# Relative-position tiles read from turned queries, and two taps on TensorE in every pooled unit

## The chip, the core and the metric

One core of a Trainium2 chip runs the whole program. TensorE multiplies matrices, VectorE and ScalarE work on elements, GpSimd (POOL) adds and issues transfers, SyncE (SP) issues transfers; 16 DMA engines carry them. The metric is the device time of one execution in microseconds (us), lower is better.

## What is computed

A feature map of 32x32 positions and 384 channels goes through four residual blocks, each behind a group normalisation: attention with pooled queries, keys and values and relative positions (layer 0), a mixture of experts (layer 1), attention with relative positions (layer 2), plain attention (layer 3). There are 12 heads of 32 channels. What the change touches, cut from the reference:

```python
q = layer_norm(dwconv3x3(q, w_pool_q), g_q, b_q)   # layer 0; k and v alike
...
rel_h = jnp.einsum('bhwc,hkc->bhwk', r_q, Rh)
rel_w = jnp.einsum('bhwc,wkc->bhwk', r_q, Rw)
attn = attn + rel_h[:, :, :, :, None] + rel_w[:, :, :, None, :]
attn = softmax(attn)
```

`Rw` differs with the column w of a query, `Rh` with its row h. So for `rel_w` all queries of one column meet one table, for `rel_h` all queries of one row.

## The kernel before

Channels lie on the 128 partitions, in three groups of four heads; the 1024 positions lie along the free axis, row by row. Five programs, one per engine, run side by side; each is written out in order by hand, and semaphores tie them together. A wait on one engine holds back everything that is queued behind it there.

**Halves.** Queries and keys are split into two fp16 halves, a high one (`high`, ScalarE, copy to fp16) and a low one (`low`, VectorE, the difference). In layers 0 and 2 the queries' halves lie in `q16`, three groups of 1024 halfwords each, and stay there for the relative tiles.

**The pooled stage of layer 0** (`pooled_qkv` on four engines) goes through nine units, (q, v, k) times three groups. For unit u TensorE projects unit u+1 into banks 0 and 1, transposes an older value unit, adds the last taps of the 3x3 filter as f32 matmuls (`pe_taps`, as many as `PE_TAPS_OF_UNIT[u]` says), averages squares for the variance (`variance`, of unit u-1), works on relative tiles, and centres the taps that VectorE has summed. VectorE does the other taps (L1348, L1350), one pass of 1024 columns each, and between them the `post` pass of unit u-2 (L1332) and its low half (L1319). ScalarE pads (L1072), copies values (L1116), takes the logarithm and exponential for the deviation of unit u-1 (L1081, L1084), drains relative tiles (L1159), squares (L1127), shifts (L1093) and makes the high half (L1104).

**Relative tiles.** There are 16 in layer 0 and 16 in layer 2: eight of kind 0 (columns, `rel_w`) and eight of kind 1 (rows, `rel_h`). A tile holds four positions and takes 12 matmuls of 96 columns (four positions, three products of halves), the table's slice as weights, the queries as moving operand. A matmul of kind 1 reads 32 neighbouring halfwords per group and fills 96 neighbouring words of a bank; one of kind 0 reads every 32nd halfword and fills every fourth word:

```python
if kind == 0:
    o = rel_src(kind, bank)[:, :, :, p]
...
q = q[:, :, :, pos] if kind == 0 else q[:, :, pos, :]
```

ScalarE drains a tile into a high half (L1159), VectorE takes the low half (L1463). In layer 0 units 4, 5 and 6 carry 4, 6 and 6 tiles (`REL_STEPS`), in banks 0 to 3; in layer 2 all 16 stand between the queries' and the keys' projections (`relative`).

**Placements.** When eight tiles of a kind are ready, SP places their high halves (`place_rel`, four transfers of 192 KB) and POOL their low halves. The halves of queries and keys are placed by `place` (transfers of 64 KB, eight per unit on SP, four on POOL). All transfers of one queue are issued in the order of the code. Before its first maxima tile in layer 2, TensorE waits for both kinds' high halves and the first key unit's (`plain_qkv`, `maxima`), before attention for all of them.

Of the kernel before, what the change touches and what calls it, by code (L numbers as in the profile page):

```python
# [30 lines left out]
F32 = mybir.dt.float32  # L31
# [26 lines left out]
PE_TAPS_OF_UNIT = (2, 2, 2, 2, 1, 0, 0, 2, 2)  # L58
# [21 lines left out]
def build(nc, x_in, params_in, wqkv_in, wproj_in, vbias_in, rel_in, fc1_in, fc2_in, fc2b_in,  # L80
          router_in, ident_in, ident16_in, center_in, average_in, same_group_in, onehot_in,
          expert_in, out):
    with ExitStack() as ctx:
# [16 lines left out]
        wproj_memory = sb("wproj", [P, PAD * PAD])  # L100
        taps_memory = sb("taps_memory", [P, 2, PE_TAPS, P])
# [37 lines left out]
        def piece(memory, i, skip=0):  # L139
# [8 lines left out]
        arena16 = arena[:, :].bitcast(F16)  # L148
        q16 = {0: [piece(ka_memory, a, GH * TOK) for a in range(2)], 2: [piece(qfull16, a) for a in range(2)]}
# [10 lines left out]
                for m in (wproj_memory[:, :], ka_memory[:, GH * TOK + 2 * CH * TOK:].bitcast(F32))]  # L160
# [4 lines left out]
        def slot(m):  # L165
# [12 lines left out]
        pe_taps = [vbias[:, 0:PE_TAPS * P].rearrange("p (i n) -> p i n", n=P),  # L178
                   taps_memory[:, 0, :, :], taps_memory[:, 1, :, :]]
# [81 lines left out]
        rel_done = sem("rel_done")  # L261
# [54 lines left out]
        REL_STEPS = {4: range(0, 4), 5: range(4, 10), 6: range(10, 16)}  # L316
# [22 lines left out]
        REL_TILES = 2 * SIDE // 4  # L339

# [48 lines left out]
        def _(sp):  # L389
# [41 lines left out]
            def place_rel_high(l):  # L431
                for kind in range(2):
                    sp.wait_ge(L[l]["rel_hi"], (kind + 1) * SIDE // 4)
                    place_rel(sp, l, kind, 0)
# [60 lines left out]
            load_proj(2, 1)  # L495
            for n, (t, g) in enumerate(PLAIN_UNITS[2]):
                if n == CH:
                    place_rel_high(2)
                place_high(2, t, g, n)
            sp.wait_ge(L[2]["prep_read"], PREP_TILES[2])  # L500
# [18 lines left out]
        def _(pool):  # L519
# [34 lines left out]
            def place_rel_low(l):  # L554
                for kind in range(2):

                    pool.wait_ge(L[l]["prep_read"], REL_AT[l] + (kind + 1) * SIDE // 4)
                    place_rel(pool, l, kind, 1)
# [26 lines left out]
        def _(pe):  # L585
# [31 lines left out]
            def pooled_qkv():  # L617
# [25 lines left out]
                for u in range(units + 2):  # L643
# [37 lines left out]
                    for n in rel_tiles(u):  # L681
                        if n == 0:
                            pe.wait_ge(lay["table_lo"], 1)
                            pe.wait_ge(lay["lo"], CH)
# [110 lines left out]
            def relative_tile(l, m, bank):  # L795

                kind, i = m // (SIDE // 4), m % (SIDE // 4)
                for p in range(4):
# [4 lines left out]
                    for a, b in PRODUCTS:  # L803
                        q = q16[l][b].rearrange("p g (h w) -> p g h w", w=SIDE)
                        q = q[:, :, :, pos] if kind == 0 else q[:, :, pos, :]
# [4 lines left out]
            def relative(l):  # L810
# [3 lines left out]
                for m in range(REL_TILES):  # L814
                    n = REL_AT[l] + m
                    pe.wait_ge(lay["prep_read"], max(n - 5, NHALF * CH))
# [210 lines left out]
        def _(act):  # L1027
# [31 lines left out]

            def pooled_qkv():  # L1060
# [50 lines left out]
                for u in range(units + 2):  # L1111
                    if u + 1 < units:
                        pad(u + 1)
                    if u >= 2 and POOL_UNITS[u - 2][0] == 2:
                        act.wait_ge(lay["vt_full"], values_before(u - 1))
                        nc.scalar.activation(values[:, POOL_UNITS[u - 2][1], :, :], banks[:, 2:4, :], ACT.Copy)\  # L1116
                            .then_inc(lay["vt_read"], 1)
                    if 1 <= u <= units:
# [11 lines left out]
                    if 1 <= u <= units and POOL_UNITS[u - 1][0] != 2:  # L1130
                        high(u - 1)
# [545 lines left out]
```

## Time and profile before

| | |
|---|---|
| median of three runs | 1038.98 us (1037.74 to 1042.45) |
| the profiled execution: its time, and its span from first to last instruction | 1040.89 us, 1038.8 us |
| granted TensorE clock, mean over the span | 0.933 |
| TensorE busy | 933.0 us (90%) |
| VectorE busy | 655.0 us (63%) |
| GpSimd busy | 505.0 us (49%) |
| ScalarE busy | 439.4 us (42%) |

The page and the answers of the trace come from one profiled execution. Of a timeline's row the first number is the start in us from the span's start, the second the time to the end of the group's last instruction, then engine, line, operation, output<-inputs by the program's names, and how many instructions the row merges; in brackets stands the engine's idle time just before, and what ended it. An f32 matmul stands as two records. A busy share says little by itself: a stage's limit is the engine that has no gaps there, or the wait that ends last.

### The profile page before, as it was taken

How to read it: one execution, taken by the hardware profiler on the slowest of the kernel's cores; microseconds unless marked ns; L12 is line 12 of the kernel's file. 1: busy time of each engine (PE TensorE's matmuls, PEld its weight loads, DVE VectorE, ACT ScalarE, POOL GpSimd, SP SyncE). 2: the span in 40 equal slices, each digit the busy share in tenths (PEclk: the TensorE clock that was granted, in tenths of full speed). 3: DMA queues.
4: the chain of work that ended last, by engine and by line, in shares of the span. 5: the costliest groups of instructions: out<-in, count | busy, mean ns of one | idle time of the engine just before them, and what ended most of it. 6: DMA issues, size and time to landing. Idle time of an engine off the chain costs nothing.

```text
span 1038.8 us, 11953 instructions
## 1 busy us (share of the span) xinstructions
PE 933.0 (90%) x4786; PEld 356.0 (34%) x4786; DVE 655.0 (63%) x978; ACT 439.4 (42%) x490; POOL 505.0 (49%) x208
## 2 busy tenths in 40 slices
PE   3999887999999987997848999999996899999988
PEld 2345431333333236333613333333234332222223
DVE  5997879666666443227429766666337886676643
ACT  2364451555555511302300455555632115565561
POOL 0010101688999920000210488988930308877781
PEclk9999995999999995888979899999997989999999
DMA  6021633010000040001491000000021600000001
GB/s 212 1 61 31 89 66 98 26 42 12 12 12 9 3 132 23 1 0 31 93 151 38 1 2 11 12 12 2 11 69 39 157 11 1 12 12 5 8 11 61
DMA packets 31983, 41.00 MB, mean 39 GB/s; under 512 B 8796, under 2 KB 23468, under 8 KB 31928
## 3 DMA queue, kind: packets, MB, share of 16 engines
q1 hardware_dynamic: 28600, 32.37, 12.5%
q0 software_dynamic: 3328, 7.87, 4.2%
q8 instruction: 38, 0.62, 0.3%
q14 instruction: 17, 0.14, 0.0%
HBM read 14.79 MB, written 1.57 MB: 16 GB/s over the span
## 4 chain that ended last, share of the span: by engine, by line
PE 71%; DVE 14%; ACT 5%; POOL 4%; SPq 3%; DMA 2%; issue 1%; DVEq 0%; POOLq 0%; ACTq 0%
PE banks L587 70%; DVE negmax_half L1384 6%; POOL probs L535 4%; SPq L376 3%; DVE probs L1350 2%; DMA ka<-stage 2%; ACT probs L1186 1%; DVE xn_o L1280 1%; DVE values L1443 1%; DVE stats L1520 1%; ACT stage L1186 1%; DVE values L1275 1%; ACT probs L1081 1%; DVE arena L1332 0%; ACT arena L1186 0%
## 5 line engine op out<-in xcount | busy, mean ns | idle before, releaser
L1384 DVE TENSOR_REDUCE negmax_half<-banks 128x1 f32<-128x512 f32 x576 | 373.4, 688 | 163.4 <-PE banks L587 162.6
L535 POOL TENSOR_TENSOR probs<-probs,arena 128x2048 f32<-128x2048 f32 x52 | 236.1, 4540 | 109.9 <-ACT arena L1186 104.2
L587 PE MATMUL banks<-ka,qa 96*128 96x512 f16 x576 | 230.5, 404 | 30.0 <-DMA ka<-stage 16.0
L587 PE MATMUL banks<-qa,ka 97*128 97x512 f16 x576 | 212.8, 387 | 2.8 <-ACT probs L1186 2.7
L1186 ACT ACTIVATE arena<-banks 128x1024 f32<-128x1024 f32 x136 | 137.7, 1024 | 97.7 <-PE banks L587 94.9
L587 PE MATMUL banks<-qb,kb 128*128 128x512 f16 x384 | 147.5, 384 | 0.0
L535 POOL TENSOR_TENSOR probs<-probs,stage 128x2048 f32<-128x2048 f32 x26 | 118.4, 4555 | 16.7 <-ACT stage L1186 13.9
L587 PEld LDWEIGHTS banks<-ka,qa 96*128 96x128 f16 x576 | 56.0, 98 | 182.0 <-DVE negmax_half L1384 130.2
L587 PE MATMUL banks<-xn_o,arena 128*128 128x512 f16 x378 | 91.8, 400 | 14.7 <-DVE xn_o L1280 13.9
L587 PEld LDWEIGHTS banks<-qa,ka 97*128 97x128 f16 x576 | 55.2, 98 | 134.0 <-ACT arena L1186 34.4
L1186 ACT ACTIVATE stage<-banks 128x1024 f32<-128x1024 f32 x64 | 65.2, 1025 | 43.1 <-PE banks L587 38.7
L587 PE MATMUL banks<-arena,values 128*32 128x512 f32 x544 | 72.4, 604 | 3.1 <-ACT arena L1186 3.1
L376 POOL DMA_DIRECT2D qb<-qfull x12 | 6.4, 538 | 122.5 <-DVE qfull L1409 122.5
L535 POOL TENSOR_TENSOR probs<-probs,qfull 128x2048 f32<-128x2048 f32 x13 | 59.0, 4538 | 11.3 <-ACT qfull L1186 10.0
L1186 ACT ACTIVATE probs<-banks 128x1024 f32<-128x1024 f32 x36 | 36.9, 1025 | 57.3 <-PE banks L587 57.3
L587 PEld LDWEIGHTS banks<-xn_o,arena 128*128 128x128 f16 x378 | 38.2, 102 | 66.4 <-DVE xn_o L1280 14.4
L587 PEld LDWEIGHTS banks<-qb,kb 128*128 128x128 f16 x384 | 38.0, 99 | 35.8 <-issue 1.5
L587 PE MATMUL banks<-xn_o,wproj 128*128 128x512 f32 x108 | 47.2, 595 | 0.0
L1186 ACT ACTIVATE qfull<-banks 128x1024 f32<-128x1024 f32 x36 | 36.6, 1024 | 21.3 <-PE banks L587 21.3
L1350 DVE SCALAR_TENSOR_TENSOR probs<-wproj,params,probs 128x1024 f32<-128x1024 f32 x33 | 42.3, 1282 | 0.8
L376 POOL DMA_DIRECT2D qb<-ka x12 | 7.1, 596 | 73.3 <-DVE ka L1319 73.3
L376 POOL DMA_DIRECT2D kb<-stage x24 | 11.8, 500 | 58.4 <-DVE stage L1319 32.2
(181 smaller groups left out, 1041.7 us busy)
## 6 DMA issues: line engine op xcount, KB each, us to landing
probs<-in_wqkv SPq DMA_DIRECT2D x6, 576.0 KB, 5.8
ka<-stage SPq DMA_DIRECT2D x48, 64.0 KB, 2.1
qa<-rinv SPq DMA_DIRECT2D x12, 256.0 KB
qa<-in_wqkv SPq DMA_DIRECT2D x3, 576.0 KB, 8.2
wproj<-in_wproj SPq DMA_DIRECT2D x3, 576.0 KB, 3.9
ka<-in_onehot SPq DMA_DIRECT2D x12, 130.0 KB
x<-in_x SPq DMA_DIRECT2D x3, 512.0 KB, 4.8
kb<-in_onehot SPq DMA_DIRECT2D x12, 128.0 KB
```

Of the source, the lines that this page charges most:

```text
L376: queue.dma_start(to, own).then_inc(L[l][("placed", "low_placed")[a] + str(n % 2)], 16)
L535: nc.gpsimd.tensor_tensor(prob(l, b, 0), prob(l, b, 0), prob(l, b, t), ALU.add)\
L587: return nc.tensor.matmul(o, lhs, rhs, start=start, stop=stop, skip_group_check=True)
L1081: nc.scalar.activation(rstd, banks[:, 2:4, :], ACT.Ln, bias=eps_col[:, :])\
L1186: nc.scalar.activation(prob(l, b, t)[:, 2 * p:2 * p + 2, :], banks[:, 2 * p:2 * p + 2, :], ACT.Exp).then_inc(lay["probs_ready"], 1)
L1275: nc.vector.tensor_scalar(dst[:, a, half(c)], x[:, a, half(c)], gn_small[:, 0, a:a + 1], gn_small[:, 3, a:a + 1], ALU.subtract, ALU.mult)\
L1280: nc.vector.tensor_tensor(xn16[:, 1, a, half(c)], xfull[:, a, half(c)], xn16[:, 0, a, half(c)], ALU.subtract).then_inc(xn_lo, 1)
L1350: ins = nc.vector.scalar_tensor_tensor(acc, src, w, acc, ALU.mult, ALU.add)
L1384: nc.vector.tensor_reduce(negmax_half[:, n // 2, n % 2:n % 2 + 1], banks[:, bank_of_maximum(l, b, n), :], AX.X, ALU.max, negate=True).then ...
L1443: nc.vector.scalar_tensor_tensor(values[:, :, k, :], banks[:, n % 6, 0:C].rearrange("p (g n) -> p g n", g=CH), 1 / WUP, vbias[:, :].rearra ...
L1520: return nc.vector.bn_stats(stats[:, n % CH, n // CH, :], x[:, n % CH, half(n // CH)])
```

## The change

* In layers 0 and 2 ScalarE makes a second copy of the queries' halves with height and width exchanged (`turn`, 128x1024 elements; the source, f32 for a high half and fp16 for a low one, is read in runs, the halfwords are written in steps of 32): six copies in each layer. In layer 0 the copies lie in the values' memory, in layer 2 in `stage` and in the projection weights' memory. `turned_ready` counts them.
* A kind-0 matmul reads 32 neighbouring halfwords of the copy. Its output pattern is as before.
* In layer 2 the rows' kind comes first (`KINDS`), on every engine. In layer 0 the 16 tiles are done in units 4 and 5, eight each.
* All nine pooled units have two taps on TensorE; before, unit 4 had one, units 5 and 6 none.
* SP loads layer 2's projection weights behind the placements of that layer, since their memory holds a copy until then. The weights of the taps move into the same memory.

```diff
@@ -55,7 +55,7 @@
 PE_TAPS = 2
-PE_TAPS_OF_UNIT = (2, 2, 2, 2, 1, 0, 0, 2, 2)
+PE_TAPS_OF_UNIT = (2,) * 9
@@ -97,8 +97,7 @@
         arena = sb("arena", [P, CH * 3 * C + KT * P])
-        wproj_memory = sb("wproj", [P, PAD * PAD])
-        taps_memory = sb("taps_memory", [P, 2, PE_TAPS, P])
+        wproj_memory = sb("wproj", [P, PAD * PAD + 2 * PE_TAPS * P])
         qfull = sb("qfull", [P, CH, TOK])
@@ -146,6 +145,8 @@
         arena16 = arena[:, :].bitcast(F16)
+        wproj16 = wproj_memory[:, :].bitcast(F16)
+        turned = {0: [piece(values16, a) for a in range(2)], 2: [piece(stage16, 0), piece(wproj16, 0)]}
         q16 = {0: [piece(ka_memory, a, GH * TOK) for a in range(2)], 2: [piece(qfull16, a) for a in range(2)]}
...
@@ -175,8 +176,9 @@
         rstd = probs[:, 1, 2:4, :].rearrange("p h n -> p (h n)")
-        pe_taps = [vbias[:, 0:PE_TAPS * P].rearrange("p (i n) -> p i n", n=P),
-                   taps_memory[:, 0, :, :], taps_memory[:, 1, :, :]]
+        pe_taps = [m.rearrange("p (i n) -> p i n", n=P)
+                   for m in (vbias[:, 0:PE_TAPS * P], wproj_memory[:, PAD * PAD:PAD * PAD + PE_TAPS * P],
+                             wproj_memory[:, PAD * PAD + PE_TAPS * P:])]
         pooled = vgroup[:, :, :].rearrange("p t n -> p (t n)")
@@ -258,7 +260,7 @@
-        rel_done = sem("rel_done")
+        turned_ready = sem("turned_ready")
@@ -313,7 +315,7 @@
-        REL_STEPS = {4: range(0, 4), 5: range(4, 10), 6: range(10, 16)}
+        REL_STEPS = {4: range(0, 8), 5: range(8, 16)}
         GAIN_AFTER_TAP, LOW_AFTER_TAP, REL_AFTER_TAP = 1, 5, 6
@@ -337,6 +339,12 @@
         REL_TILES = 2 * SIDE // 4
+        KINDS = {0: (0, 1), 2: (1, 0)}
+        def kind_and_index(l, m):
+            return KINDS[l][m // (SIDE // 4)], m % (SIDE // 4)
@@ -429,8 +437,8 @@
             def place_rel_high(l):
-                for kind in range(2):
-                    sp.wait_ge(L[l]["rel_hi"], (kind + 1) * SIDE // 4)
+                for n, kind in enumerate(KINDS[l]):
+                    sp.wait_ge(L[l]["rel_hi"], (n + 1) * SIDE // 4)
                     place_rel(sp, l, kind, 0)
@@ -492,11 +500,11 @@
             sp.wait_ge(L[0]["x_done"], CH * NHALF)
-            load_proj(2, 1)
             for n, (t, g) in enumerate(PLAIN_UNITS[2]):
...
                 place_high(2, t, g, n)
+            load_proj(2, 1)
             sp.wait_ge(L[2]["prep_read"], PREP_TILES[2])
@@ -552,9 +560,9 @@
             def place_rel_low(l):
-                for kind in range(2):
-                    pool.wait_ge(L[l]["prep_read"], REL_AT[l] + (kind + 1) * SIDE // 4)
+                for n, kind in enumerate(KINDS[l]):
+                    pool.wait_ge(L[l]["prep_read"], REL_AT[l] + (n + 1) * SIDE // 4)
                     place_rel(pool, l, kind, 1)
@@ -681,7 +689,7 @@
                             pe.wait_ge(lay["table_lo"], 1)
-                            pe.wait_ge(lay["lo"], CH)
+                            pe.wait_ge(turned_ready, 2 * CH)
                         if n == rel_tiles(u)[0]:
@@ -794,15 +802,15 @@
-                kind, i = m // (SIDE // 4), m % (SIDE // 4)
+                kind, i = kind_and_index(l, m)
                 for p in range(4):
...
                     for a, b in PRODUCTS:
-                        q = q16[l][b].rearrange("p g (h w) -> p g h w", w=SIDE)
-                        q = q[:, :, :, pos] if kind == 0 else q[:, :, pos, :]
+                        source = q16[l][b] if kind else turned[l][b]
+                        q = source.rearrange("p g (i s) -> p g i s", s=SIDE)[:, :, pos, :]
                         last = mm(o, rel_tab[:, a, kind, GH * (SIDE - 1 - pos):GH * (2 * SIDE - 1 - pos)], q,
@@ -813,6 +821,8 @@
                     n = REL_AT[l] + m
+                    if kind_and_index(l, m) == (0, 0):
+                        pe.wait_ge(turned_ready, 4 * CH)
                     pe.wait_ge(lay["prep_read"], max(n - 5, NHALF * CH))
@@ -1057,6 +1067,17 @@
+            def turn(dst, src):
+                nc.scalar.activation(dst.rearrange("p (w h) -> p h w", h=SIDE),
+                                     src.rearrange("p (h w) -> p h w", w=SIDE), ACT.Copy)\
+                    .then_inc(turned_ready, 1)
+            def turn_low(l, g):
+                act.wait_ge(L[l]["lo"], g + 1)
+                turn(turned[l][1][:, g, :], q16[l][1][:, g, :])
             def pooled_qkv():
@@ -1115,6 +1136,8 @@
                             .then_inc(lay["vt_read"], 1)
+                    if 2 <= u < 2 + CH:
+                        turn_low(0, u - 2)
                     if 1 <= u <= units:
@@ -1129,6 +1152,8 @@
                         high(u - 1)
+                    if 1 <= u <= CH:
+                        turn(turned[0][0][:, u - 1, :], target(u - 1))
                     if u == CH - 1:
@@ -1139,12 +1164,17 @@
                     if l == 2 and n == CH:
+                        turn_low(2, CH - 1)
                         relative(l)
...
                     nc.scalar.activation(half_of(l, t, g, n, 0), src, ACT.Copy).then_inc(lay["hi"], 1)
+                    if l == 2 and n < CH:
+                        turn(turned[2][0][:, g, :], src)
+                        if n >= 1:
+                            turn_low(2, n - 1)
@@ -1154,7 +1184,7 @@
-                kind, i = m // (SIDE // 4), m % (SIDE // 4)
+                kind, i = kind_and_index(l, m)
                 act.wait_ge(L[l]["prep_full"], REL_AT[l] + m + 1)
@@ -1418,6 +1448,8 @@
                         dve.wait_ge(lay["lo"], before[-1] + 1)
+                    if l == 2 and before and before[-1] < CH:
+                        dve.wait_ge(turned_ready, 2 * CH + (2 * before[-1] if before[-1] else 1))
                     for c in range(NHALF):
@@ -1457,7 +1489,7 @@
-                kind, i = m // (SIDE // 4), m % (SIDE // 4)
+                kind, i = kind_and_index(l, m)
                 high, low = (rel_out(rows, kind, i) for rows in rel_stage[l][kind])
```

TensorE in the pooled stage, units 4 and 5, before: projections (`xn_o,arena`), taps (`wproj,taps_memory`, pad against tap weights), variance (`probs,average`), relative tiles (`ka,rel_tab`) and centring (`probs,center`).

```order
L587 MATMUL banks<-xn_o,arena 128x512 x18
L587 MATMUL banks<-wproj,taps_memory 128x512 x2
L587 MATMUL banks<-probs,average 128x512 x2
L587 MATMUL banks<-ka,rel_tab 128x96 x48
L587 MATMUL banks<-probs,center 128x512 x2
L587 MATMUL banks<-xn_o,arena 128x512 x18
L654 MATMUL banks<-ident,arena 128x128 x8
L587 MATMUL banks<-probs,average 128x512 x2
L587 MATMUL banks<-ka,rel_tab 128x96 x72
L587 MATMUL banks<-probs,center 128x512 x2
```

The same place with the change (`values,rel_tab` are tiles that read the turned copies).

```order
L595 MATMUL banks<-xn_o,arena 128x512 x18
L595 MATMUL banks<-wproj 128x512 x4
L595 MATMUL banks<-probs,average 128x512 x2
L595 MATMUL banks<-values,rel_tab 128x96 x96
L595 MATMUL banks<-probs,center 128x512 x2
L595 MATMUL banks<-xn_o,arena 128x512 x18
L662 MATMUL banks<-ident,arena 128x128 x8
L595 MATMUL banks<-ka,wproj 128x512 x4
L595 MATMUL banks<-probs,average 128x512 x2
L595 MATMUL banks<-ka,rel_tab 128x96 x96
L595 MATMUL banks<-probs,center 128x512 x2
```

Unit 4 carries all eight tiles of kind 0, and unit 5's variance stands behind four matmuls of taps that were not there.

ScalarE in layer 2 before, from the queries' high halves (L1147) over the tiles (L1159) to the first key unit.

```order
L1147 ACTIVATE qfull<-probs 128x1024
L1147 ACTIVATE qfull<-arena 128x1024
L1147 ACTIVATE qfull<-probs 128x1024
L1159 ACTIVATE probs<-banks 128x96x4 x8
L1159 ACTIVATE values<-banks 128x4x3x32 x8
L1147 ACTIVATE stage<-probs 128x1024
```

The same place with the change (L1173 the high halves, L1072 the turns, L1189 the tiles).

```order
L1173 ACTIVATE qfull<-probs 128x1024
L1072 ACTIVATE stage<-probs 128x32x32
L1173 ACTIVATE qfull<-arena 128x1024
L1072 ACTIVATE stage<-arena 128x32x32
L1072 ACTIVATE wproj<-qfull 128x32x32
L1173 ACTIVATE qfull<-probs 128x1024
L1072 ACTIVATE stage<-probs 128x32x32
L1072 ACTIVATE wproj<-qfull 128x32x32 x2
L1189 ACTIVATE values<-banks 128x4x3x32 x8
L1189 ACTIVATE probs<-banks 128x96x4 x8
L1173 ACTIVATE stage<-probs 128x1024
```

Six turns stand ahead of the first tile, and the tiles of kind 1 (into `values`) ahead of those of kind 0.

## Rows read from the trace of the kernel before

**Rows 1.** The page's chain that ended last, shares by engine
```profile
PE 71%; DVE 14%; ACT 5%; POOL 4%; SPq 3%; DMA 2%; issue 1%; DVEq 0%; POOLq 0%; ACTq 0%
```

**Rows 2.** Timeline (start, duration, engine, line, operation), DVE, pooled unit 3
```profile
59.60 0.75 DVE L1348 TENSOR_SCALAR probs<-ka,params 128x1024 f32<-128x1024 f32 x1
...
61.70 1.28 DVE L1332 SCALAR_TENSOR_TENSOR qfull<-banks,params,probs 128x1024 f32<-128x1024 f32 x1
...
62.90 5.24 DVE L1350 SCALAR_TENSOR_TENSOR probs<-ka,params,probs 128x1024 f32<-128x1024 f32 x4
...
71.11 0.75 DVE L1348 TENSOR_SCALAR probs<-wproj,params 128x1024 f32<-128x1024 f32 x1
```

**Rows 3.** Timeline, DVE, first passes of units 5 to 7, late post pass
```profile
90.06 0.74 DVE L1348 TENSOR_SCALAR probs<-ka,params 128x1024 f32<-128x1024 f32 x1
...
108.86 0.74 DVE L1348 TENSOR_SCALAR probs<-wproj,params 128x1024 f32<-128x1024 f32 x1
...
125.77 0.75 DVE L1348 TENSOR_SCALAR probs<-ka,params 128x1024 f32<-128x1024 f32 x1
...
139.97 1.28 DVE L1332 SCALAR_TENSOR_TENSOR arena<-banks,kgb,probs 128x1024 f32<-128x1024 f32 x1 [2.35 <-ACT probs L1084]
```

**Rows 4.** Timeline, relative tiles of unit 4, in brackets idle time ahead
```profile
79.68 1.22 DVE L1319 TENSOR_TENSOR ka<-qfull,ka 128x1024 f16<-128x1024 f32 x1
...
81.01 8.02 PE L587 MATMUL banks<-ka,rel_tab 128*128 128x96 f16 x48 [1.06 <-issue]
...
85.13 0.49 ACT L1159 ACTIVATE stage<-banks 128x384 f16<-128x384 f32 x1 [1.47 <-PE banks L587]
```

**Rows 5.** Timeline, TensorE and ScalarE in the pooled stage
```profile
43.13 3.60 PE L587 MATMUL banks<-ka,vbias 128*128 128x512 f32 x8
...
96.99 1.96 PE L587 MATMUL banks<-probs,average 128*128 128x512 f32 x4 [1.21 <-ACT values L1116]
...
101.09 0.47 ACT L1159 ACTIVATE stage<-banks 128x384 f16<-128x384 f32 x1
...
109.45 4.05 PE L587 MATMUL banks<-xn_o,arena 128*128 128x512 f16 x18
...
137.68 1.11 ACT L1081 ACTIVATE probs<-banks,eps_col 128x1024 f32<-128x1024 f32 x1 [4.13 <-PE banks L587]
```

**Rows 6.** ScalarE groups by form, 484 to 545 us: busy, mean ns, idle before
```profile
L1159 ACT ACTIVATE values<-banks 128x384 f16<-128x384 f32 x8 | 3.9, 492 | 0.1
L1159 ACT ACTIVATE probs<-banks 128x384 f16<-128x384 f32 x8 | 3.9, 491 | 13.9 <-PE banks L587 13.9
```

**Rows 7.** Stretches: PE, PEld, DVE, ACT, POOL busy (count), granted clock, DMA, GB/s
```profile
496.64:498.60 1.96, 1.96 (x13) 1.48 (x14) 0.00 (x0) 0.00 (x0) 1.76 (x4) 0.50 0.71 172
...
512.40:516.40 4.00, 4.00 (x96) 4.00 (x95) 3.31 (x7) 3.70 (x8) 2.27 (x4) 1.00 0.57 107
```

**Rows 8.** Timeline, layer 2's relative stage
```profile
489.96 1.06 ACT L1147 ACTIVATE qfull<-arena 128x1024 f16<-128x1024 f32 x1 [2.83 <-DVE arena L1428]
...
494.16 1.06 ACT L1147 ACTIVATE qfull<-probs 128x1024 f16<-128x1024 f32 x1 [3.14 <-DMA qb<-qfull]
...
500.27 2.52 SPq L376 DMA_DIRECT2D qb<-qfull  x4
...
513.08 4.06 ACT L1159 ACTIVATE values<-banks 128x384 f16<-128x384 f32 x8
513.09 2.79 SPq L383 DMA_DIRECT2D qa<-probs  x4
...
541.51 0.59 PE L587 MATMUL banks<-ka,qa 96*128 96x512 f16 x1 [14.53 <-DMA ka<-stage]
```

**Rows 9.** Stretches of that stage, columns as in rows 7
```profile
505.00:510.00 5.00, 5.00 (x32) 3.52 (x31) 1.67 (x3) 1.18 (x3) 0.00 (x0) 1.00 0.00 0
...
515.00:520.00 5.00, 5.00 (x55) 3.11 (x53) 3.48 (x7) 2.07 (x5) 3.19 (x7) 1.00 1.08 147
```

**Rows 10.** The page's DMA issues: count, size of each, median us to landing
```profile
wproj<-in_wproj SPq DMA_DIRECT2D x3, 576.0 KB, 3.9
```

More of the change, by code:

```diff
@@ L159, in build @@
         pads = [m.rearrange("p (r c) -> p r c", c=PAD)
-                for m in (wproj_memory[:, :], ka_memory[:, GH * TOK + 2 * CH * TOK:].bitcast(F32))]
+                for m in (wproj_memory[:, 0:PAD * PAD], ka_memory[:, GH * TOK + 2 * CH * TOK:].bitcast(F32))]
         OUT_BANKS = (0, 1, 2, 3, 6, 7)
```

## The prediction

> **What bounds the kernel now.** First comes the chain of work that ended last. TensorE holds 71% of it and VectorE 14% [rows 1], but such shares mix stages with different limits, so I read the two stages that the change touches from the timeline: whose queue is full there, and which wait ends last.
>
> The pooled stage of layer 0 (29 to 151 us) is VectorE's where no relative tile runs. Unit 3's passes follow each other without a gap from 59.60 to 71.11 us, 11.51 us; one tap pass is 1.31 us (5.24 for four), the post pass 1.28 [rows 2]. From unit 4 on the starts lie further apart: 71.11, 90.06, 108.86, 125.77, so 18.95, 18.80 and 16.91 us [rows 2, 3]. In unit 4 TensorE is the late one: 48 small matmuls take 8.02 us, and ScalarE, who drains a tile in 0.49, sits idle 1.47 before it, so a tile of kind 0 is due every 1.96 us [rows 4].
>
> In layer 2 the same kind-0 tiles leave ScalarE idle 13.9 us over eight tiles, while kind 1 leaves 0.1 [rows 6]; its eight tiles pass in 4.06 us, 0.51 each [rows 8]. What ends last is not TensorE, though. The first placement of a finished kind is issued at 513.09; the DMA engines are idle from 505 to 510 (share 0.00), full from 515 on (1.08), and TensorE then waits 14.53 us until 541.51 [rows 8, 9]. This stage ends at the moment when its placements have drained, so what counts is when they start.
>
> **The change part by part.**
>
> *Price of a kind-0 tile.* A tile is 12 matmuls of 96 columns: 1.96 us now, 163 ns each, 1.70 ns per column. Before it warmed up, at a granted clock of 0.50 (the 1.2 GHz level), the first 13 took the same 1.96 us [rows 7], so the array's clock does not set this pace; a memory does. But a kind-0 matmul hops twice: it reads every 32nd halfword of a query and writes every fourth word of its bank. The change takes away the read's hop alone; the output access pattern stays. Lower bound 0.51 us a tile (kind 1, no hop) [rows 8], upper bound 1.96 (the write's hop was the limit). No row has one hop alone. I take 1.0 us: the nearest pace between the two is that of the f32 taps, 8 passes of 512 columns in 3.60 us or 0.88 ns per column [rows 5], and 12 x 96 x 0.88 ns = 1.0 us.
>
> The Trainium skill, "Advanced Engine Details and Errata", section Memory Cachelines, says that SBUF has lines of 16 bytes and wants two hits on each, and that PSUM has lines of 8 bytes, where any non-contiguous access slows matmuls significantly. The first sentence speaks for this change, the second against it; by the second alone a tile would stay near 1.96 us, which is the rival "the bank's hop" below; no run here shows the two apart.
>
> *Price of a turn.* Twelve ScalarE copies of 128x1024 are new, each writing single halfwords 64 bytes apart. Lower bound 1.06 us, the contiguous copy of this size [rows 8]; it is added work, so not below that. Upper bound 1.06 x 1.96 / 0.51 = 4.1 us, if ScalarE's writes suffer as TensorE's reads do in proportion. Writing runs of four halfwords at that step costs ScalarE nothing (491 against 492 ns, [rows 6]), but a run of one is shown nowhere. I take 1.9 us: 1024 single hops at TensorE's 1.70 ns, and 0.15 of fixed cost.
>
> *Pooled stage, up to unit 5.* The turn of a unit's high half follows its high copy on ScalarE, and the turn of its low half stands there ahead of the next logarithm, waiting for VectorE's low pass. Queued behind that wait are the logarithm and the exponential which VectorE's post pass needs. Worked through ScalarE's queue at 1.9 us a turn, that puts unit 4's start 0.9 us later (72.0); its low pass ends at 82.2 instead of 80.90 (79.68 + 1.22, [rows 4]), and the last turn is done at 84.2. TensorE's tiles start there instead of at 81.01 [rows 4]. There are eight now instead of four: 8.0 us at my price, plus 0.5 of ScalarE and 0.6 of VectorE behind the last. Unit 5 starts at 93.3, 3.2 us later than 90.06.
>
> *Unit 5.* From 90.06 to ScalarE's first drain at 101.09 are 11.03 us [rows 3, 5]. Two taps on TensorE (3.60, [rows 5]) come in ahead of the variance and cover the 1.21 us that it waited for the value copy: +2.4. Eight tiles of kind 1, 8 x 0.51 + 0.6 = 4.7 us, take the place of the 7.8 us from there to 108.86. Sum 18.1; unit 6 starts at 111.4, 2.5 late.
>
> *Units 6 to 8.* Here the change pays: no tiles, and seven passes on VectorE instead of nine. In all five passes leave it, 5 x 1.31 = 6.6 us; TensorE gets 5 x 1.8 = 9.0 (3.60 for two taps). Seven passes with one post are 10.0 us against 16.91 [rows 3]: unit 7 starts at 121.4, 4.4 early. That is less than TensorE's own step there: 4.05 for a projection, 3.60 for taps, twice 1.9 for variance and centring, and the transposes, over 11.4 us [rows 5]. So the post pass waits: in unit 7's step it would be due 2.1 us after 121.4, but the variance ahead of it on TensorE ends at 122.5, and the logarithm and the exponential take 1.1 each [rows 5]; it starts at 124.9, and unit 8 at 132.7. In unit 8's step the variance ends at 134.5, and the post pass starts at 137.0 instead of 139.97 [rows 3]. Layer 0 gains **3 us**.
>
> *Layer 2.* Kind 1 goes first and needs no turn. But ScalarE's queue now holds six turns: the second high copy ends at 491.0 [rows 8], two turns later it is 494.8, the third high copy ends at 495.9 (before 495.2), three more turns reach 501.6, and eight tiles of 0.51 reach 505.7. SP has issued the queries' placements by then (500.27 + 2.52 = 502.8, [rows 8]), so the first relative placement goes out at 505.7 instead of 513.09, 7.4 us early. From there the DMA engines have the same bytes to move at the same pace. One kind is 16 / 2 x 192 KB = 1.6 MB, or 10.5 us at the 147 GB/s of [rows 9], so the queue lasts until about 517; kind 0 at 1.0 us a tile is ready at 512, the first keys at 517. It does not run dry. Some 0.4 us of query placements are still in it at the start. Layer 2 gains **7 us**; what is late next is the same wait, still some 14 us long.
>
> *At nothing.* The projection's weights (576 KB, 3.9 us, [rows 10]) are loaded behind the last key placements instead of ahead of the first: SP issues the load about 540 us in, and the output stage wants it some 200 us later. Behind it on SP stand the value bias and the first rows of maxima, which wait for later work anyway. Without that cover it would cost its 3.9 us. The two places where VectorE waits for a turn before it overwrites the source, and the tap weights' new home, cost nothing: the turn is over 2 us or more before.
>
> Sum: 3 + 7 = 10 us off the profiled execution's 1040.9 us, so 1030.9; the runs' median lies 1.9 us under that execution, so **1029 us**.
>
> **The rivals.**
>
> *Cheap turns.* At 1.06 us each ScalarE is never late: layer 2's first placement is bound by SP at 502.8 (10 us early), and unit 4 starts on time, which gives layer 0 4.7 us. With it 1024, and 1022 if kind-0 tiles also fall to 0.51 (2.1 more in unit 4). For it: runs of four cost nothing. Against: runs of one are a different access.
>
> *The bank's hop.* Kind-0 tiles stay at 1.96 us. Then unit 4 has 15.7 us of them, unit 5 starts at 101.1, 11 us late, and layer 0 loses 4.8. Layer 2 still gains from kind 1 going first, but kind 0 ends at 519.4, the DMA queue runs dry for about 4 us, and 5.5 remain. Sum +0.7 us faster: 1038. For it: the output is untouched, and no row separates the hops. Against: only that the read hops four times as far as the write. This is what the skill's second sentence would give.
>
> *Dear turns (slower).* All on ScalarE. At 4.1 us layer 2's third high copy ends at 501.6, the turns at 513.9, kind 1 at 518, 5 us later than 513.09; in layer 0 the logarithms behind the turns make unit 4 start 4 us late and unit 5 some 13 late, of which units 6 to 8 give back 6. Loss 12 us: 1051. It decides from about 3 us a turn; at 2.7 us there are 3 us left to gain (1036).
>
> **How the numbers follow.** My forecast (turns near 1.9, kind 0 at 0.5 to 1.0; 1025 to 1033) gets 0.50, cheap turns 0.12, turns near 2.7 us 0.15, the bank's hop 0.15, dear turns 0.08. The likeliest gives 1029. The range 1022 to 1039 takes in all but the dear turns and the slow end of the bank's hop. A measurement of this kernel tells 0.5% (5.2 us) from no change: faster holds the forecast, the cheap turns without the bank's hop, and little of the 2.7 us case, 0.62; slower is the dear turns, with a tail, 0.09; 0.29 is left for the same.
>
> **What the profile will show.** A turn's mean duration (1.9 us); a kind-0 tile's spacing in unit 4 (1.0 us, ScalarE's idle before it near 0.5); unit 5's first pass late by 3 us and the post pass in unit 8's step early by 3; the first relative placement of layer 2 near 505.7 less layer 0's gain, and the first keys landing 7 us nearer to it. The prediction is wrong if a turn is over 3 us, if kind 0 stays at 1.96, or if the DMA wait does not shrink with the earlier start.

## The result and the profile after

The changed kernel takes **1063.75 us** (median; 1060.54 to 1066.62) against 1038.36 of the kernel before in the same comparison: ratio 1.0235, interval 1.0193 to 1.0278. It is slower by 2.4%; the forecast was 1029, range 1022 to 1039. The profiled execution has a span of 1060.0 us where the one before had 1038.8.

The page's chain of the changed kernel answers [rows 1]: ScalarE's share has doubled, from 5% to 10%, and L1072, the turn, stands in it under three names.

```profile
PE 68%; DVE 13%; ACT 10%; POOL 4%; issue 2%; SPq 2%; DMA 2%; DVEq 0%; POOLq 0%; ACTq 0%
```

The groups by form (count, busy us, mean ns of one, idle before) give the price of a turn: 4.6 to 4.9 us, 4.76 in the mean of the twelve, from f32 and from fp16 alike, in both layers. Three of the five groups:

```profile
L1072 ACT ACTIVATE wproj<-qfull 128x1024 f16<-128x1024 f16 x3 | 14.3, 4928 | 0.0
L1072 ACT ACTIVATE values<-qfull 128x1024 f16<-128x1024 f32 x3 | 14.2, 4741 | 0.0
L1072 ACT ACTIVATE values<-ka 128x1024 f16<-128x1024 f16 x3 | 14.1, 4705 | 0.0
```

What that does in the pooled stage is seen on ScalarE in unit 3's step. The logarithm (L1102) and the exponential (L1105) which VectorE's post pass needs stand behind two turns:

```profile
54.76 4.75 ACT L1072 ACTIVATE values<-qfull 128x1024 f16<-128x1024 f32 x1
58.99 1.52 ACT L1093 ACTIVATE ka<-banks,params 128x512 f32<-128x512 f32 x2
60.38 4.74 ACT L1072 ACTIVATE values<-ka 128x1024 f16<-128x1024 f16 x1
64.61 1.36 ACT L1102 ACTIVATE probs<-banks,eps_col 128x1024 f32<-128x1024 f32 x1
66.00 1.06 ACT L1105 ACTIVATE probs<-probs 128x1024 f32<-128x1024 f32 x1
```

VectorE's timeline answers [rows 2, 3]. Its post pass, which ran without a gap, now waits 4.55 and 4.50 us in units 3 and 4; units 4, 5 and 8 start at 76.96, 108.60 and 146.86 (before 71.11, 90.06, 135.55), and the post pass in unit 8's step at 150.81, not at 139.97.

```profile
67.16 1.28 DVE L1362 SCALAR_TENSOR_TENSOR qfull<-banks,params,probs 128x1024 f32<-128x1024 f32 x1 [4.55 <-ACT probs L1105]
...
76.96 0.82 DVE L1378 TENSOR_SCALAR probs<-wproj,params 128x1024 f32<-128x1024 f32 x1 [0.31 <-ACT wproj L1093]
...
83.60 1.28 DVE L1362 SCALAR_TENSOR_TENSOR qfull<-banks,params,probs 128x1024 f32<-128x1024 f32 x1 [4.50 <-ACT probs L1105]
...
108.60 0.74 DVE L1378 TENSOR_SCALAR probs<-ka,params 128x1024 f32<-128x1024 f32 x1
...
150.81 1.28 DVE L1362 SCALAR_TENSOR_TENSOR arena<-banks,kgb,probs 128x1024 f32<-128x1024 f32 x1 [1.89 <-ACT probs L1105]
```

The stretches (columns as in rows 7) say it in one number: ScalarE is busy 15.43 of 16 us here. It has become this step's bound, and while it turns the last low half, from 93.0 to 97.5, TensorE and VectorE do nothing.

```profile
60.00:76.00 16.00, 11.26 (x34) 4.63 (x34) 10.91 (x11) 15.43 (x10) 2.77 (x5) 1.00 0.21 51
...
93.00:97.50 4.50, 0.00 (x1) 0.04 (x2) 0.00 (x0) 4.50 (x2) 0.70 (x2) 0.70 0.24 59
```

The tiles of kind 0 themselves do what the change says. Their drains in unit 4 answer [rows 4]: spaced by 0.99 us, ScalarE idle 0.50 before each, where it was 1.96 and 1.47.

```profile
103.64 0.49 ACT L1189 ACTIVATE stage<-banks 128x384 f16<-128x384 f32 x1 [0.50 <-PE banks L595]
104.63 0.49 ACT L1189 ACTIVATE stage<-banks 128x384 f16<-128x384 f32 x1 [0.50 <-PE banks L595]
```

Layer 2 answers [rows 8]. From the first placement of a query to the first placement of a finished kind it was 25.9 us (487.16 to 513.09); now it is 32.3. Between lie the turns:

```profile
498.37 4.71 ACT L1072 ACTIVATE stage<-probs 128x1024 f16<-128x1024 f32 x1
498.53 2.69 SPq L384 DMA_DIRECT2D qa<-qfull  x4
...
512.42 1.33 ACT L1173 ACTIVATE qfull<-probs 128x1024 f16<-128x1024 f32 x1
...
517.83 9.39 ACT L1072 ACTIVATE wproj<-qfull 128x1024 f16<-128x1024 f16 x2
526.74 3.11 ACT L1189 ACTIVATE values<-banks 128x384 f16<-128x384 f32 x7
...
530.84 2.80 SPq L391 DMA_DIRECT2D qa<-values  x4
...
561.27 0.59 PE L595 MATMUL banks<-ka,qa 96*128 96x512 f16 x1 [11.95 <-DMA ka<-stage]
```

The late layer 0 is 10.8 us of the loss, and layer 2 adds 8.4 (62.7 us from its first placement to the end of the DMA wait, 54.35 before): 19.2 of the 21.2 us between the two spans. One wait that the forecast put at nothing is there as well: at 503.17 VectorE waits 1.92 us for a turn (`ACT stage L1072`) before it overwrites that turn's source. What it adds to the time is not shown, as ScalarE's queue is late there anyway.

### The profile page after: what moved, and what is told of

Read it like the earlier page. It is cut to its first block, busy times and chain, and to the rows that moved or that the text cites. A ratio compares the mean times of both kernels' runs of the same rounds, so it can differ in the third digit from the quotient of the medians.

```text
span 1060.0 us, 11996 instructions
## 1 busy us (share of the span) xinstructions
PE 931.2 (88%) x4806; PEld 359.1 (34%) x4806; DVE 648.8 (61%) x973; ACT 491.6 (46%) x502; POOL 504.3 (48%) x208
## 3 DMA queue, kind: packets, MB, share of 16 engines
q1 hardware_dynamic: 28600, 32.37, 12.5%
## 4 chain that ended last, share of the span: by engine, by line
PE 68%; DVE 13%; ACT 10%; POOL 4%; issue 2%; SPq 2%; DMA 2%; DVEq 0%; POOLq 0%; ACTq 0%
PE banks L595 67%; DVE negmax_half L1414 7%; POOL probs L543 3%; ACT values L1072 3%; SPq L384 2%; ACT wproj L1072 1%; DMA ka<-stage 1%; ACT stage L1072 1%; ACT probs L1216 1%; DVE probs L1380 1%; ACT probs L1102 1%; DVE values L1475 1%; ACT probs L1105 1%; ACT arena L1216 1%; DVE stats L1552 1%
## 5 line engine op out<-in xcount | busy, mean ns | idle before, releaser
L1216 ACT ACTIVATE arena<-banks 128x1024 f32<-128x1024 f32 x136 | 137.7, 1024 | 98.5 <-PE banks L595 95.7
L595 PEld LDWEIGHTS banks<-ka,qa 96*128 96x128 f16 x576 | 55.9, 98 | 179.1 <-DVE negmax_half L1414 128.4
L1216 ACT ACTIVATE stage<-banks 128x1024 f32<-128x1024 f32 x64 | 65.1, 1024 | 43.1 <-PE banks L595 38.7
L1216 ACT ACTIVATE probs<-banks 128x1024 f32<-128x1024 f32 x36 | 36.9, 1025 | 56.7 <-PE banks L595 56.7
L1216 ACT ACTIVATE qfull<-banks 128x1024 f32<-128x1024 f32 x36 | 36.7, 1024 | 21.3 <-PE banks L595 21.3
L1380 DVE SCALAR_TENSOR_TENSOR probs<-wproj,params,probs 128x1024 f32<-128x1024 f32 x30 | 38.5, 1283 | 0.8
```

What stands on the lines that cost most here:

```text
L595: return nc.tensor.matmul(o, lhs, rhs, start=start, stop=stop, skip_group_check=True)
L1216: nc.scalar.activation(prob(l, b, t)[:, 2 * p:2 * p + 2, :], banks[:, 2 * p:2 * p + 2, :], ACT.Exp).then_inc(lay["probs_ready"], 1)
L1380: ins = nc.vector.scalar_tensor_tensor(acc, src, w, acc, ALU.mult, ALU.add)
```

## The experiments

The theory is that the scattered write made the turns dear and that the rest of the forecast stands. The rival is that the waits and taps cost the time, whatever a turn costs. Medians are in the table at the end of this section.

**1. The hop taken out of the turns, or put on their reading side.** The same twelve copies, at the same places with the same waits, once as plain copies and once with the hop on the source:

```diff
-  nc.scalar.activation(dst.rearrange("p (w h) -> p h w", h=SIDE),
-                       src.rearrange("p (h w) -> p h w", w=SIDE), ACT.Copy)
+  nc.scalar.activation(dst, src, ACT.Copy)                              # plain
+  nc.scalar.activation(dst.rearrange("p (w h) -> p w h", h=SIDE),       # reading hop
+                       src.rearrange("p (h w) -> p w h", w=SIDE), ACT.Copy)
```

> The changed kernel with the twelve turns written as plain contiguous copies of the same size (the kind-0 tiles then read rows instead of columns; nothing else differs). Theory A, the price of the turns' single halfwords is the whole loss: a turn falls from 4.73 us to about 1.06, the rest of the forecast's sum holds, and the time is that of its rival of cheap turns, 1024 us (1021 to 1029), with layer 2's first relative placement near 503 less layer 0's gain. Theory B, the loss is in what the change queues (a wait for VectorE's low pass ahead of the logarithm, five more tap passes on TensorE, tiles in two units): the time stays above 1040 although the turns are cheap.

> The changed kernel with the hop of a turn on the reading side: source read in steps of 32 elements (64 bytes in fp16, 128 in f32), destination written in runs. Same result. Theory A1, only scattered writes of ScalarE are dear: a turn costs 1.06 to 1.9 us and the time is 1022 to 1031. Theory A2, a scattered access costs about 4.5 ns an element on whichever side it is: a turn stays at 4.7 us and the time at 1060 to 1066.

Plain: 1029.55 us, ratio 0.9905 (0.9878 to 0.9931). Reading hop: **1032.08**, ratio 0.9925 (0.9901 to 0.9949). Theories A and A1 hold, though both times lie just above their ranges (1029 and 1031). The waits, the taps and the orders are all still there, and the kernel is faster than before; so the rival falls. The twelve turns now cost 1.04 and 1.97 us in the mean; two groups of the reading hop:

```profile
L1072 ACT ACTIVATE values<-qfull 128x1024 f16<-128x1024 f32 x3 | 6.0, 2008 | 0.0
L1072 ACT ACTIVATE wproj<-qfull 128x1024 f16<-128x1024 f16 x3 | 5.6, 1911 | 0.0
```

**2. What in a write is dear.** Each of the twelve turns got another pattern of writes.

```diff
+  return (runs(2), singles(2), runs(4), singles(4), runs(8), singles(8),
+          singles(16), singles(64), singles(256), singles(32), singles(1), runs(16))[i]
```

(`singles(n)`: steps of n halfwords; `runs(n)`: n neighbours every 64 bytes; the tenth writes f32 words.)

> The changed kernel with each of the twelve turns in another write pattern, to read prices from the trace alone (the relative tiles of kind 0 then work on permuted data; one turn writes zeros as f32 words). Theory R, each run of neighbouring halfwords costs ScalarE one write of about 4.5 ns, whatever the step: runs of two 512 x 4.5 = 2.4 us, runs of four 1.2, of eight and sixteen 1.06, single halfwords at steps of 4, 8, 16, 32, 128 and 512 bytes all 4.7, 512 single f32 words 2.4. Theory S, the step of 64 bytes is what hurts (a bank or a line met again and again): single halfwords at 4 and 8 bytes cost 1.06 to 2, those at 128 and 512 bytes 4.7 or more, and runs of two at 64 bytes stay near 4.7. Theory H, halfwords are dear because a word must be read and merged: single f32 words at 64 bytes cost 0.6 to 0.8 us, runs of two 1.06.

ScalarE's timeline, in this order: runs of two; singles at 4, 8 and 16 bytes; at 32, 128 and 512; 512 single words at 64; a plain copy and runs of sixteen together.

```profile
56.01 1.08 ACT L1097 ACTIVATE values<-qfull 128x1024 f16<-128x1024 f32 x1
...
60.27 1.35 ACT L1097 ACTIVATE values<-ka 128x1024 f16<-128x1024 f16 x1 [2.05 <-DVE ka L1373]
...
71.50 2.51 ACT L1097 ACTIVATE values<-ka 128x1024 f16<-128x1024 f16 x1 [1.56 <-DVE ka L1373]
...
83.78 4.73 ACT L1097 ACTIVATE values<-ka 128x1024 f16<-128x1024 f16 x1 [2.01 <-DVE ka L1373]
...
486.80 4.57 ACT L1097 ACTIVATE stage<-probs 128x1024 f16<-128x1024 f32 x1
...
492.12 4.75 ACT L1097 ACTIVATE stage<-arena 128x1024 f16<-128x1024 f32 x1
496.37 5.04 ACT L1097 ACTIVATE wproj<-qfull 128x1024 f16<-128x1024 f16 x1
...
502.16 1.05 ACT L1097 ACTIVATE stage<-probs 128x512 f32<-128x512 f32 x1
503.02 1.99 ACT L1097 ACTIVATE wproj<-qfull 128x1024 f16<-128x1024 f16 x2
```

No theory holds whole. R falls: runs of two cost 1.08 us, not 2.4. S has the order of the singles (1.35, 2.51, 4.73, then 4.57 to 5.04), but runs of two at 64 bytes are free. H has the runs of two; single words cost 2.05 ns each (1.05 us for 512), more than it said, but less than half of a lone halfword's 4.6. The prices fit one rule: a halfword is dear when its neighbour in the same word is not written with it, and the price is paid about once for each 16 bytes that the write comes to, 4.73 us for 1024 of them, 2.51 for 512, 1.35 for 256. That the rest of the word is read back and merged would fit; no run shows it. The Trainium skill, "Advanced Engine Details and Errata", section Memory Cachelines, gives SBUF lines of 16 bytes and asks for two hits on each. The flat price from 16 bytes on agrees; the 2.51 us at 8 bytes, with two hits on each line, do not.

On other engines:

```diff
+  nc.gpsimd.tensor_copy(*low_turn(0, n)).then_inc(low_turned, 1)   # layer 0
+  nc.vector.tensor_copy(*low_turn(2, u)).then_inc(low_turned, 1)   # layer 2
```

> The changed kernel with the hop of a turn on the reading side; the three low turns of layer 0 are made by GpSimd and those of layer 2 by VectorE, to read prices from the trace alone: on each engine one turn writes single halfwords 64 bytes apart, one reads them so, one copies in runs (the relative tiles of kind 0 then work partly on rows). Theory A, the price of a scattered halfword is ScalarE's own: VectorE's three copies cost alike, 0.5 to 1.3 us, GpSimd's alike too. Theory B, it is the memory's: writing single halfwords costs 4.7 us on VectorE and on GpSimd as well, reading them no more than 2.

In the order writing hop, reading hop, runs:

```profile
61.97 4.71 POOL L597 COPY values<-ka 128x1024 f16<-128x1024 f16 x1
...
77.45 1.92 POOL L597 COPY values<-ka 128x1024 f16<-128x1024 f16 x1
...
90.59 1.05 POOL L597 COPY values<-ka 128x1024 f16<-128x1024 f16 x1
...
493.68 2.43 DVE L1455 COPY wproj<-qfull 128x1024 f16<-128x1024 f16 x1
...
499.00 1.02 DVE L1455 COPY wproj<-qfull 128x1024 f16<-128x1024 f16 x1
...
503.13 0.43 DVE L1455 COPY wproj<-qfull 128x1024 f16<-128x1024 f16 x1
```

It is not ScalarE's own: GpSimd pays the same 4.71, 1.92 and 1.05. VectorE has the same order at about half of each; B's 4.7 for it was wrong.

**3. From which price the change loses, and in which layer.**

```diff
-  dst.rearrange("p (w h) -> p h w", h=SIDE), src.rearrange("p (h w) -> p h w", w=SIDE)
+  dst.rearrange("p (w h) -> p h w", h=4), src.rearrange("p (h w) -> p h w", h=4)
```

> The changed kernel with its twelve turns writing single halfwords 8 bytes apart, which by the price run is 2.51 us a turn (the tiles of kind 0 then work on permuted queries). This tests the forecast's slope: it gave 1036 at 2.7 us a turn and named 3 us as the point from which the change loses. Theory A, a steady slope: every 0.1 us of a turn costs about 1 us, between 1032 at 1.97 and 1063.75 at 4.73; 1038 (1036.5 to 1040). Theory B, there is a knee: up to about 3 us the turns lie in ScalarE's idle time and beside SP's issues; 1032 to 1035.

1033.49 us: B's time, and a bend. By the medians the kernel loses 2.7 us for each us of price from 1.04 to 2.50 us a turn, and 13.4 from there to 4.76. Where it begins is less sure, as the runs with turns of 1.97 and 2.50 overlap (1030.15 to 1032.64, 1032.06 to 1037.53). In the traces the two stages together (post pass in unit 8's step and end of the DMA wait, in the table below) lose 2.4 us from 1.04 to 1.97, 3.8 from there to 2.50 and 25.1 from there to 4.76. So the bend lies nearer to 2 us than to B's 3. For layer 0 that could have been read from the trace of before. In unit 3's step (a stretch, columns as in rows 7) ScalarE is busy 7.02 of 11.50 us:

```profile
59.60:71.10 11.50, 11.37 (x35) 5.01 (x36) 11.29 (x11) 7.02 (x9) 3.31 (x6) 1.00 0.33 80
```

The 4.48 us left hold two turns of 2.2 us; what is beyond that would be paid at each of the two turns of a step. That is roughly what came: the step is 11.6, 12.5, 12.9 and 16.4 us long with turns of 1.04, 1.97, 2.50 and 4.76.

With layer 2's turns alone mended:

```diff
-  turn(turned[2][0][:, g, :], src)
+  turn(turned[2][0][:, g, :], src, "p w h")     # the low halves alike
```

> The changed kernel with the hop on the reading side in layer 2's six turns alone; layer 0's six write single halfwords as in the change. Theory A, the two layers' losses are separate and add: layer 0 keeps its loss of 13.1 us against the kernel with twelve mended turns (1032.1), 1045 us (1043 to 1048). Theory B, layer 0's lateness is taken up by the maxima and the attention behind it, and nearly all of the loss is layer 2's: 1034 to 1038.

1046.83: A. Layer 0's post pass in unit 8's step comes at 150.24 as in the changed kernel, layer 2 runs as in the mended one (17.0 and 47.6 us): separate losses that add.

**4. The change's other parts.** The order of the kinds in layer 2 alone, in the kernel before:

```diff
-  for kind in range(2):
-      sp.wait_ge(L[l]["rel_hi"], (kind + 1) * SIDE // 4)
+  for n, kind in enumerate(KINDS[l]):           # layer 2: (1, 0)
+      sp.wait_ge(L[l]["rel_hi"], (n + 1) * SIDE // 4)
```

> The kernel before with one part of the change alone: in layer 2 the rows' kind goes first on every engine, kind 0 still reads columns at 1.96 us a tile. Theory A, the kinds' order itself is worth what the forecast's rival counted: the first relative placement goes out about 503 to 505 instead of 513.09, the DMA queue then runs dry for about 4 us before kind 0 is ready, 5.5 us are gained, 1033 us (ratio 0.995). Theory B, the DMA wait ends with the last kind whichever goes first, and kind 0 ends no earlier: 1036 to 1040, no change.

1034.06, ratio 0.9949 (0.9928 to 0.9969): A. The first relative placement goes out 15.7 us after the first query's instead of 25.9, and the DMA wait ends 5.4 us earlier.

Layer 2 without turns, beside turns with the reading hop in layer 0:

```diff
-  source = q16[l][b] if kind else turned[l][b]
+  source = turned[0][b] if (l, kind) == (0, 0) else q16[l][b]
```

> The changed kernel with turns (hop on the reading side) in layer 0 alone; layer 2 keeps the new order of kinds and reads columns by hops. Theory A, layer 2's six turns bring little beyond the order, since the DMA queue is what ends that stage: the time is about 1.7 us over that with twelve turns, 1034 (1032 to 1035). Theory B, the turns are what layer 2 gains by, and kind 0 at 1.96 us a tile starves the queue: 1036 to 1039.

1033.73: A. Layer 2's turns are worth about 1.6 us over the order, which is free; the runs of the two kernels overlap, but in the traces the DMA wait too ends 1.4 us earlier with them.

The taps of before, beside mended turns:

```diff
-PE_TAPS_OF_UNIT = (2,) * 9
+PE_TAPS_OF_UNIT = (2, 2, 2, 2, 1, 0, 0, 2, 2)
```

> The changed kernel with the hop of a turn on the reading side and with the taps of the kernel before (one tap of unit 4 on TensorE, none of units 5 and 6). Theory A, as the forecast has it, the two taps in every unit pay in units 5 and 6 only: unit 6's step grows from 9.8 us to 12.5 (nine passes and a post pass), unit 5's shrinks by 1 to 2 as its variance has no taps ahead of it; 1033 to 1035 against 1032. Theory B, TensorE is late in these units and taps ahead of the variance cost more than the passes they save: without them 1028 to 1031.

1033.25. Unit 6's step is 12.4 us as A had it, unit 5's did not shrink (18.2 against 17.4). By its trace layer 0 is 4.4 us later, by the medians the kernel 1.2 slower: the taps help, how much stays open within these two. That the 16 tiles moved into units 4 and 5 was not tried by itself.

**5. The hop into the bank.** Kind-0 tiles written as kind-1 tiles are; the drains pick the positions apart:

```diff
-  if kind == 0:
-      o = rel_src(kind, bank)[:, :, :, p]
-  return src.rearrange("p (g n s) -> p g n s", s=4, g=CH)
+  return src.rearrange("p (s g n) -> p g n s", s=4, g=CH)
```

> The changed kernel with the hop of a turn on the reading side, and a kind-0 tile written into its bank in runs of 96 words as a kind-1 tile is; ScalarE and VectorE then pick the four positions apart when they drain it. Same result. Theory A, the bank's hop is all that is left of a kind-0 tile's price: 0.99 us falls to 0.51, unit 4 of the pooled stage is 8 x 0.48 = 3.9 us shorter, layer 2's second kind is ready as much earlier but its DMA queue is full by then; 1028 us (1026 to 1030) against 1032 with the hop. Theory B, the drains pay for it: reading a bank in steps of 96 words costs ScalarE and VectorE more than 0.49 and 0.5 us, a tile stays at 0.8 to 1.0 and the time at 1031 to 1034.

> The kernel before with one thing changed: a kind-0 tile is written into its bank in runs of 96 words; its queries are still read in steps of 32 halfwords. Theory A, the two hops add up: a tile falls from 1.96 to 1.96 - (0.99 - 0.51) = 1.48 us, the pooled stage is about 3 us shorter and the first relative placement of layer 2 goes out 3.9 us earlier; 1033 us (1031 to 1036). Theory B, the slower of two paces counts, and the reading hop is the slower: the tile stays at 1.9 to 1.96 us and the time at 1038 to 1040.

With mended turns **1027.40 us, ratio 0.9879 (0.9858 to 0.9899)**, the best of all here. Four tiles take 2.20 us of TensorE, 0.55 each, and ScalarE's drains cost what they did, 0.49. Unit 4's step is 2.9 us shorter (18.5 against 21.4), not 3.9. Four tiles:

```profile
85.50 2.20 PE L595 MATMUL banks<-values,rel_tab 128*128 128x96 f16 x48 [1.71 <-issue]
```

In the kernel before the same edit gains nothing and loses 4.1 us by the medians (ratio 1.0044, 1.0027 to 1.0061). A tile stays at 1.96, as B has it: the two hops do not add, the slower counts. But the granted clock, 0.50 at the start of layer 2's kind-0 tiles in both kernels ([rows 7] for the kernel before), stayed at 0.50 through all of them, where [rows 9] had 1.00 for the same stretch, and the kind-1 tiles behind took 0.96 us instead of 0.51 until it rose. In layer 0 it fell too: 0.51 from 109 to 113 us, at the end of unit 5's tiles and behind them, where the kernel before had 1.00. The stretch in this kernel, and then in the next:

```profile
505.00:510.00 5.00, 5.00 (x33) 3.79 (x31) 1.61 (x3) 1.47 (x3) 0.00 (x0) 0.50 0.12 26
```

To see whether that was an accident, the same in layer 2 once more, with turns in layer 0 alone:

> Turns with the hop on the reading side in layer 0 alone, and kind-0 tiles written into their banks in runs in both layers. Layer 0's tiles have no hop left, layer 2's kind 0 has the reading hop alone. Theory A, what happened to the kernel before with banks written in runs repeats: in layer 2's kind-0 tiles TensorE is granted 0.50 where it had 1.00, a tile stays at 1.96 us, the key projections behind start slow; layer 0 gains 3.9 and layer 2 loses about 2 against the 1033.7 with the bank's hop: 1032 (1030 to 1034). Theory B, that fall of the clock was an accident: granted 1.00 in those tiles, 1029.8 (1028 to 1031).

```profile
505.00:510.00 5.00, 5.00 (x32) 3.79 (x31) 1.57 (x3) 0.98 (x2) 0.00 (x0) 0.50 1.09 131
```

1031.79, and 0.50 again, after 1.00 in the tiles of kind 1 ahead: A for the clock, which was no accident. A's loss of 2 us in layer 2 does not show at the DMA wait (49.4 us from the first placement to its end, 49.3 with the bank's hop). With both hops layer 2's stretch from 505 to 510 us had 1.00 in three kernels (before, order of kinds alone, turns in layer 0 alone). That makes no rule: in layer 0 of the kernel before, tiles with both hops lost it as well, 0.50 from 84 to 86 us within this stretch:

```profile
81.00:89.00 8.00, 7.99 (x49) 5.88 (x50) 3.97 (x5) 2.63 (x5) 2.11 (x4) 0.79 0.25 60
```

| kernel | median us | post pass in unit 8's step | first query placed to first kind placed | to the end of the DMA wait |
|---|---|---|---|---|
| before (profile shown ahead) | 1038.98 | 139.97 | 25.9 | 54.35 |
| changed | 1063.75 | 150.81 | 32.3 | 62.7 |
| turns as plain copies | 1029.55 | 134.94 | 15.8 | 47.3 |
| reading hop | 1032.08 | 136.75 | 17.0 | 47.9 |
| singles at 8 bytes | 1033.49 | 138.62 | 19.3 | 49.8 |
| order of kinds alone | 1034.06 | 139.36 | 15.7 | 49.0 |
| turns in layer 0 alone | 1033.73 | 136.72 | 15.8 | 49.3 |
| reading hop, old taps | 1033.25 | 141.13 | 17.0 | 48.0 |
| reading hop, banks in runs | 1027.40 | 133.96 | 17.0 | 47.5 |
| before, banks in runs | 1043.70 | 143.14 | 25.9 | 55.9 |
| reading hop in layer 2, writing hop in layer 0 | 1046.83 | 150.24 | 17.0 | 47.6 |
| turns in layer 0 alone, banks in runs | 1031.79 | 133.55 | 15.7 | 49.4 |

The post pass is counted from the start of the program, the last two columns from the first placement of a query in layer 2, all in us of one profile. The kernel before took 1039.5 to 1039.8 beside these (1038.36 beside the changed one). The two kernels with mixed turns, built for their prices, took 1039.94 and 1044.35 (one run each). Runs of one kernel differ by up to 9 us; in the profiles a stretch that no edit touches, from the last `mrow` copy of layer 0 to the first high copy of layer 2, takes 146.4 us in some (reading hop, order of kinds alone), 148.1 in two and 149.2 to 149.6 in others (before, changed and plain copies among them), and from the end of the DMA wait to the end of the program it is 496.8 to 501.8. So differences of 1 or 2 us between medians settle little; the stages' own times are the better witness.

## Why the prediction was wrong

**The step that failed is the price of a turn**: "I take 1.9 us: 1024 single hops at TensorE's 1.70 ns, and 0.15 of fixed cost", with 4.1 as its upper bound. It measured 4.76 in the mean, outside the bounds. The 1.70 ns are a *reading* engine's; for a turn that reads by hops 1.9 is right (1.97), but the change writes by hops. And the row that writes runs of four halfwords at no cost [rows 6] says nothing of runs of one: the border lies between one and two.

**The upper bound** scaled a copy by another engine's slowdown. The rival "dear turns" had the mechanism, ScalarE's queue in both layers, and 1051 us at 4.1; it got 0.08, and its own price was still too low. Its "decides from about 3 us" fits the runs (a gain at 2.50, a loss at 4.76). Its slope up to there was 7 us from 1.9 to 2.7, which is 4.6 for the step from 1.97 to 2.50; the medians show 1.4, the two stages in the traces 3.8, so whether it was too steep stays open.

**Price of a kind-0 tile**: 1.0 forecast, 0.99 measured. That is luck: the pace was borrowed from the f32 taps, an access of another kind, and what stands behind it is the bank's hop (0.55 without). The rival "the bank's hop" was wrong to make it the limit of the old tile: with that hop gone and the reading one left, a tile still takes 1.96.

**Pooled stage**, with the price mended: units 4, 5, 6, 7 and 8 were forecast to start at 72.0, 93.3, 111.4, 121.4 and 132.7, the late post pass at 137.0. With a turn of 1.97 they came at 73.16, 94.55, 111.93, 121.71, 132.80 and 136.75. Some of that closeness is luck: unit 0 began at 29.75 in that trace and at 28.69 before, so the steps behind it were together about a microsecond shorter than worked out. As changed, unit 5 is 18.5 us late, and the steps behind give 7.7 of it back; the dear-turns rival had 13 and 6.

**Layer 2**: with the mended turns the first kind was placed 8.9 us earlier (7.4 forecast) and the wait ended 6.45 earlier (7), both counted from the first placement of a query. The queue gives 2.5 back, not 0.4: from the first placement of a kind to the end of the wait it takes 30.9 us instead of 28.4. That the order of the kinds and not the faster tiles brings most of it was not said in the forecast; only its rival had it, and its 5.5 measured 5.4.

**The sum at the price it assumed.** The two stages gained 3.2 and 6.45 us, 9.7 of the 10 forecast; by the medians the kernel with turns of 1.97 is 7.4 us faster, 1032.08 where the forecast had 1029. That lies in its 1025 to 1033; the 3 us that are missing are less than the two untouched stretches under the table differ by from profile to profile.

Cheap turns were forecast at 1024; the plain copies gave 1029.55. Both layers' steps came as worked out (134.94 for the post pass, 10.2 us at the first placement), but the DMA wait ended 7.1 us earlier, not 10: the same queue.

## What to carry to other kernels

A copy that rearranges halfwords should read by hops and write in runs; where it must write scattered, two neighbours at a time cost ScalarE nothing here. Price an access by a row of the same direction and the same run length, and where no row has it, measure the copy alone before it is built into a queue. For work added to an engine, look up its idle time in each step first: up to about that it was nearly free here, beyond it nearly every microsecond was paid (from 2.50 to 4.76 us a turn, twelve turns are 27 us more work, and the two stages lost 25).

## What was unexpected in the hardware

* A lone halfword written to SBUF costs ScalarE 4.5 to 4.9 ns at steps from 16 to 512 bytes, and GpSimd 4.6 at 64 bytes; a pair of neighbours costs ScalarE no more than a plain copy (1.08 us at 64 bytes). VectorE's writing hop is 2.43 us against 0.43 for its plain copy.
* A matmul's two hops do not add: 1.96 us a tile with both, 1.96 with the reading hop alone, 0.99 with the bank's alone, 0.55 with none.
* With the reading hop alone, TensorE's granted clock was 0.50 (1.2 GHz) in the stretch from 505 to 510 us in two kernels; with both hops it was 1.00 (2.4 GHz) there in three, at the same pace. But with both hops too it was 0.50 for a while in layer 0 of the kernel before. Why is open.
